# Last MLP tiles in another PSUM bank, row maxima in other steps and two units' leads, causal maxima masked on VectorE

**Trace summary.** One profiled execution on the slowest core, in us unless ns is written; L12 is line 12 of the kernel. 1 busy time (PEld: TensorE's weight loads), 2 busy tenths in 40 slices (PEclk: granted clock), 3 DMA queues, 4 the chain that ended last, 5 costly groups with the idle time before them and its releaser, 6 DMA issues.

```text
span 5398.7 us, 69019 instructions
## 1 busy us (share of the span) xinstructions
PE 4766.1 (88%) x25220; PEld 1891.7 (35%) x25220; DVE 2635.8 (49%) x5280; ACT 2287.3 (42%) x2869; POOL 919.6 (17%) x831
## 2 busy tenths in 40 slices
PE   5888888888888888888899988888885999999999
PEld 2333333333233333333444433333332333333333
DVE  5544445446666444444345565454431555545554
ACT  3444444445554434434444444444431433333332
POOL 0111111101110101101011111111000433333333
PEclk8999999999999999999999999999997999999999
DMA  1111111111111000001021121111101000000000
GB/s 56 36 38 45 36 46 43 38 60 61 62 67 49 33 29 34 29 28 37 29 74 57 57 71 40 49 42 34 34 28 67 1 12 12 12 12 1 12 12 9
DMA packets 152296, 201.67 MB, mean 37 GB/s; under 512 B 18993, under 2 KB 102321, under 8 KB 150706
## 3 DMA queue, kind: packets, MB, share of 16 engines
q1 hardware_dynamic: 151986, 197.31, 10.7%
HBM read 128.86 MB, written 68.42 MB: 37 GB/s over the span
## 4 chain that ended last, share of the span: by engine, by line
PE 70%; DVE 14%; issue 9%; ACT 5%; DMA 1%; DVEq 0%; SPq 0%; ACTq 0%; POOL 0%; POOLq 0%
PE psT L604 9%; PE small L554 7%; PE psT L680 7%; PE psT L688 7%; PE psO L625 6%; PE small L561 6%; PE psS L582 6%; PE psT L814 4%; DVE nmb L1043 4%; PE psT L610 3%; DVE out L1040 3%; ACT probs L871 3%; PE psT L554 2%; PE psT L779 2%; PE psO L829 2%
## 5 line engine op out<-in xcount | busy, mean ns | idle before, releaser
L871 ACT ACTIVATE probs<-psT 128x1024 f32<-128x1024 f32 (+3 forms) x1280 | 1158.9, 958 | 1206.0 <-PE psT L610 560.8
L1043 DVE TENSOR_REDUCE nmb<-psS 128x2 bf16<-128x1024 f32 (+3 forms) x768 | 839.3, 1093 | 675.4 <-PE psS L582 412.5
L604 PE MATMUL psT<-low 32*128 32x512 f32 (+3 forms) x5120 | 740.1, 621 | 149.5 <-DVE xe L1102 59.1
L582 PE MATMUL psS<-out 32*128 32x512 bf16 (+3 forms) x2560 | 484.9, 375 | 279.7 <-DVE nmb L1043 139.3
L1040 DVE CUSTOM_DVE_ANT_0 out<-psS,pens_sb 128x512 f32<-128x512 f32 x1024 | 665.8, 687 | 111.9 <-issue 84.7
L625 PE MATMUL psO<-probs,V 128*32 128x512 f32 (+3 forms) x5120 | 657.3, 586 | 1.0 <-ACT probs L871 1.0
L1209 DVE TENSOR_REDUCE parts<-psS 128x2 bf16<-128x1024 f32 x256 | 314.9, 1230 | 522.5 <-PE psS L801 522.5
L582 PEld LDWEIGHTS psS<-out 32*128 32x128 bf16 x2560 | 120.8, 91 | 1056.5 <-DVE nmb L1043 456.4
L981 ACT ACTIVATE probs<-psT 128x1024 f32<-128x1024 f32 x256 | 262.2, 1024 | 526.0 <-PE psT L817 526.0
L680 PE MATMUL psT<-out,W 128*128 128x512 f32 x768 | 387.4, 631 | 22.2 <-ACT out L893 22.2
L688 PE MATMUL psT<-W,gel 128*128 128x256 f32 x1536 | 378.4, 391 | 0.8 <-ACT gel L916 0.8
(11 more groups left out here) (152 smaller groups left out, 5077.2 us busy)
## 6 DMA issues: line engine op xcount, KB each, us to landing
o_mid<-out SPq DMA_DIRECT2D x160, 256.0 KB, 2.0
oN<-o_mid SPq DMA_DIRECT2D x160, 128.0 KB
oN<-r_mid SPq DMA_DIRECT2D x80, 256.0 KB
x_mid<-xe SPq DMA_DIRECT2D x40, 512.0 KB, 2.9
xw<-x_mid SPq DMA_DIRECT2D x36, 512.0 KB, 4.1
xe<-x_mid SPq DMA_DIRECT2D x36, 512.0 KB, 4.8
cT<-ctxT SPq DMA_DIRECT2D x20, 512.0 KB, 3.7
W<-wm SPq DMA_DIRECT2D x6, 1024.0 KB, 7.6
```

What stands on the lines that cost most here:

```text
L582: last = nc.tensor.matmul(psS[e][:, 0:n], Qb[rows_of(j), q, a, c, qt * P:(qt + 1) * P], Kb[rows_of(j), q, c, 0:n], start=True, stop=u.s != ...
L604: last = nc.tensor.matmul(psT[j][:, q0:S], Kf[rows_of(j), q, a, c, kt * P:(kt + 1) * P], Qf[rows_of(j), q, a, c, q0:S], start=True, stop=p ...
L871: nc.scalar.activation(probs[:, i % 2, two, q0:S], psT_all[:, two, q0:S], ACT.Exp, scale=float(DH) ** -0.5)\
L1043: nc.vector.tensor_reduce(nmb4[:, g % 2, qt, row:row + 33:32], psS_both[:, :, 0:n], AX, ALU.max)\
```

**Starting point.**

- median of three runs: 5414.97 us
- profiled execution, time / span: 5400.48 us / 5398.7 us
- TensorE matmul busy: 4766.1 us (88%), mean granted clock 0.965
- VectorE busy: 2635.8 us (49%)
- ScalarE busy: 2287.3 us (42%)
- GpSimd busy: 919.6 us (17%)

**Task.**

```python
# unit 0 (mask per batch, MLP), 1 (memory), 2 (mask SxS, MLP), 3 (causal), 4 (memory, MLP)
attn = softmax(where(mask, -inf, q @ k.T * scale))
x = x + (attn @ v) @ w_o + b_o
# after units 0, 2 and 4
x = x + gelu(layer_norm(x) @ w1 + b1) @ w2 + b2       # hidden size 1024
# unit 5, the last block: 16 heads of 64, no mask, no MLP
x = x + softmax((rms_norm(x) @ wq) @ (ctx @ wk).T) @ (ctx @ wv) @ wo
```

**Change tried.** The MLP's third and fourth token tiles go to `small` instead of `psT[3]`, as a new use `z`; their addition is split in two. The MLP's first product waits for each half of its input by itself. A unit that starts in an MLP body has 24 pairs of maxima ahead, others 16; `maxima_plan` says how many pairs stand before the scores, beside them and after the fills of each step. Some uses of `small` move. For the causal unit, two matmuls that added the triangle to `psS` go, and VectorE reads `tri_row`, a row of zeros with the triangle at its end, in the masked form of the maximum (two reductions and a memset in place of one reduction).

```diff
-LEAD = 8
-CUR_USES = {True: {"m1": 1, "m2": 15, "m3": 17}, False: {"m1": 1, "m2": 15, "m3": 21}}
+CUR_USES = {True: {"m1": 1, "m2": 11, "m3": 17}, False: {"m1": 1, "m2": 10, "m3": 21}}
-MLP_USES = {"h0": 18, "h1": 19}
+MLP_USES = {"h0": 18, "h1": 19, "z": 19.5}
-NXT_USES = {True: {"x0": 7, "x1": 8, "q0": 9, "k0": 16, "q1": 21, "k1": 23, "v0": 25, "m0": 27, "v1": 29},
+NXT_USES = {True: {"x0": 7, "x1": 8, "q0": 9, "k0": 16, "q1": 21, "m0": 22, "k1": 23, "v0": 25, "v1": 27},
+LEADS = {True: 24, False: 16}
+IN_BLOCK = 16
+def maxima_plan(mlp, out):
+    if mlp:
+        last = (1, 1, 0) if out > IN_BLOCK else (0, 0, 0)
+        return [(0, 0, 0)] + 8 * [(1, 0, 0)] + 3 * [(0, 0, 0)] + 4 * [last]
+    if out > LEADS[False]:
+        return 8 * [(1, 1, 0)] + 4 * [(1, 1, 1)] + 2 * [(1, 1, 0)] + 2 * [(1, 2, 1)]
+    return 16 * [(1, 1, 0)]
...
 def reads(s):
-    return 2 if s in MASKED else 1
+    return 2 if s in (*MASKED, CAUSAL) else 1
...
             def max_scores(place, u, i, k, ahead):
                     if ahead:
-                        pe.wait_ge(small_read, place.fills("nxt", "k0") + 2)
+                        pe.wait_ge(small_read, place.fills("nxt", f"k{c}") + 2)
...
-                                            start=True, stop=u.s != CAUSAL)
-                if u.s == CAUSAL:
-                    for e in range(2):
-                        last = nc.tensor.matmul(psS[e][:, n - P:n], identb[:], trib[:, 0, :], start=False, stop=True)
+                                            start=True, stop=True)
...
             def hidden(place, u, m):
                 for c in range(C):
+                    if m == 0:
+                        pe.wait_ge(small_read, place.fills("prev", f"h{c}") + 2)
...
             def from_hidden(place, u, t, part):
+                dst = psT[2] if t < 2 else small[:]
-                if t % 2 and part:
+                if t == 1 and part:
                     last.then_inc(sem["z_full"], 1)
+                if t == 3 and part:
+                    last.then_inc(small_full, 1)
...
             def body(place, prev, cur, nxt):
+                for i, (before, beside, after) in enumerate(place.body.maxima()):
...
+                    maxima(before)
                     if cur is not None:
-                            pe.wait_ge(sem["z_read"], count("z_read", prev, 2))
+                            pe.wait_ge(sem["z_read"], count("z_read", prev, 1))
                         exp_scores(place, cur, i)
...
             def maximum(u, i, k):
-                if u.s in MASKED:
+                if reads(u.s) == 2:
+                    penalty = tri_row[:, S - n:S] if u.s == CAUSAL else pens[:, 0, qt * S:(qt + 1) * S]
...
+                        nc.vector.tensor_tensor_reduce(junk[:, e, 0:n], psS[e][:, 0:n], penalty, 1.0, -3.0e38,
...
+            def mlp(place, u, nxt):
+                for n in range(IN_BLOCK):
+                    if nxt is not None:
+                        maximum(nxt, n // 2, n % 2)
+                    if n == 3 * IN_BLOCK // 4:
+                        take_hidden(place, u, 0)
+                take_hidden(place, u, 1)
```

More of the change, by code:

```diff
@@ L54 @@
 MLP_AFTER = 9
-CUR_USES = {True: {"m1": 1, "m2": 15, "m3": 17}, False: {"m1": 1, "m2": 15, "m3": 21}}
+CUR_USES = {True: {"m1": 1, "m2": 11, "m3": 17}, False: {"m1": 1, "m2": 10, "m3": 21}}
 Y_USES = {True: {"y0": 10, "y1": 12}, False: {"y0": 17, "y1": 19}}
-MLP_USES = {"h0": 18, "h1": 19}
+MLP_USES = {"h0": 18, "h1": 19, "z": 19.5}
 CTX_USES = {True: {"c0": 13, "c1": 14}, False: {"c0": 12, "c1": 12}}
-NXT_USES = {True: {"x0": 7, "x1": 8, "q0": 9, "k0": 16, "q1": 21, "k1": 23, "v0": 25, "m0": 27, "v1": 29},
+NXT_USES = {True: {"x0": 7, "x1": 8, "q0": 9, "k0": 16, "q1": 21, "m0": 22, "k1": 23, "v0": 25, "v1": 27},
             False: {"x0": 7, "x1": 9, "q0": 11, "k0": 13, "q1": 23, "m0": 25, "k1": 27, "v0": 29, "v1": 31}}
 COUNT_USES = {"w": 30}
-MASKS_AT = 15
+MASKS_AT = {True: 17, False: 15}
+LEADS = {True: 24, False: 16}
[7 more added lines that the diff above has]
+    return 16 * [(1, 1, 0)]
 X_STATS, X_NORMALISE = (2, 3), (5, 6)
@@ L97, in __init__, with maxima @@
             found += [(k, "nxt", u) for u, k in COUNT_USES.items()]
+        self.out = LEADS[False]
         self.uses = sorted(found, key=lambda f: f[0])
         self.order = {(who, u): i for i, (_, who, u) in enumerate(self.uses)}
+    def maxima(self):
+        n, steps = LEADS[self.mlp] if self.cur is not None else 2 * STEPS, []
+        for i, counts in enumerate(maxima_plan(self.mlp, self.out)):
+            if self.cur is None and i < STEPS // 2:
+                steps.append(([], [], []))
+                continue
+            step = []
+            for k in counts:
+                pairs = range(n, n + k)
+                n += k
+                step.append([divmod(at, 2 * STEPS) for at in pairs if at < 2 * STEPS or self.nxt is not None])
+            steps.append(tuple(step))
+            if self.mlp and i == MLP_AFTER:
+                n += IN_BLOCK
+        return steps
     def at(self, slot):
@@ L158, in schedule, with with_leads @@
     return out
-SCHEDULE = schedule()
+def with_leads(parts):
+    bodies = [body for _, part in parts for body, *_ in part]
+    for body, after in zip(bodies, bodies[1:]):
+        body.out = LEADS[after.mlp]
+    return parts
+SCHEDULE = with_leads(schedule())
 FILLS = sum(len(body.uses) * max(turns, 1) for turns, bodies in SCHEDULE for body, *_ in bodies)
@@ L204, in per_unit @@
         "s_full": 2 * STEPS, "s_read": 2 * STEPS * reads(s),
-        "f_full": FC * mlp, "f_read": FC * mlp, "z_full": 2 * mlp, "z_read": 2 * mlp,
+        "f_full": FC * mlp, "f_read": FC * mlp, "z_full": mlp, "z_read": mlp,
         "st_full": 2 * STEPS, "exp_done": 2 * STEPS,
@@ L345, in build @@
         trib = sb("trib", [P, 2, P], BF16)
+        tri_row = sb("tri_row", [P, S], BF16)
         trif = probs[:, 0, 0, 0:2 * P].rearrange("p (a n) -> p a n", a=2)
@@ L440, in store @@
                 dst = tokens(at_row(x_mid, u))
[L441 to L444, removed]
+                sp.wait_ge(small_read, place.fills("prev", "z" if u.s in MLP else "y1") + 2)
                 sp.dma_start(dst, xe[:]).then_inc(sem["x_out"], 16)
@@ L673, in fill, with hidden @@
                 last.then_inc(small_full, 1)
-            def hidden(u, m):
+            def hidden(place, u, m):
                 if m >= 2:
@@ L679, in hidden, with from_hidden @@
                 for c in range(C):
+                    if m == 0:
+                        pe.wait_ge(small_read, place.fills("prev", f"h{c}") + 2)
                     last = nc.tensor.matmul(psT[m % 2], W1[:, c, m * P:(m + 1) * P], hM[:, c, :], start=c == 0, stop=c == C - 1)
                 last.then_inc(sem["f_full"], 1)
-            def from_hidden(u, t, part):
+            def from_hidden(place, u, t, part):
                 if t == 0 and part == 0:
                     pe.wait_ge(sem["f_read"], count("f_read", u, FC))
+                dst = psT[2] if t < 2 else small[:]
                 for m in range(FC // 2 * part, FC // 2 * (part + 1)):
-                    last = nc.tensor.matmul(psT[2 + t // 2][:, (t % 2) * D:(t % 2 + 1) * D], gel[:, m, t * P:(t + 1) * P], W2[:, m, :],
+                    last = nc.tensor.matmul(dst[:, (t % 2) * D:(t % 2 + 1) * D], gel[:, m, t * P:(t + 1) * P], W2[:, m, :],
                                             start=m == 0, stop=m == FC - 1)
-                if t % 2 and part:
+                if t == 1 and part:
                     last.then_inc(sem["z_full"], 1)
+                if t == 3 and part:
+                    last.then_inc(small_full, 1)
             def mlp(place, u, cur, nxt):
@@ L697, in maximum_next @@
                         max_scores(place, nxt, n // 2, n % 2, True)
-                pe.wait_ge(small_read, place.fills("prev", "h1") + 2)
                 if cur is not None:
@@ L702, in mlp @@
                 for m in range(FC):
-                    hidden(u, m)
+                    hidden(place, u, m)
                     maximum_next(m)
@@ L708, in mlp, with maxima @@
                     for part in range(2):
-                        from_hidden(u, t, part)
+                        from_hidden(place, u, t, part)
                         maximum_next(FC + 2 * t + part)
             def body(place, prev, cur, nxt):
-                for i in range(STEPS):
-                    who, u, at = ("cur", cur, i + LEAD) if i < LEAD else ("nxt", nxt, i - LEAD)
-                    maxima = u is not None and (i < LEAD or not place.body.mlp)
+                units = (cur, nxt)
+                def maxima(pairs):
+                    for ahead, n in pairs:
+                        max_scores(place, units[ahead], n // 2, n % 2, ahead)
+                for i, (before, beside, after) in enumerate(place.body.maxima()):
                     late = place.body.at(2 * i + 1)
-                    if maxima:
-                        max_scores(place, u, at, 0, who == "nxt")
```

(55 more changed lines are left out.)

**Outcome.** New time over old: 0.971, so faster.

The kernel after took 5253.29 us (median of four runs, 5242.84 to 5260.82), the one before 5411.27 us beside it: a ratio of 0.971, 95% interval 0.9693 to 0.9727, or about 157 us less. The forecast was 5330 us.

A forecast was written before the change was run, and what follows sets the result against it. TensorE was taken to set the pace, idling mostly for VectorE to free a PSUM bank. Terms -55 - 12 - 38 - 45 + 46 + 17 + 10 = -77 us, likeliest -85 us, gave 5330 us, 8 times in 10 between 5275 and 5390.

The forecast's parts named there:

- its likeliest value: Whole kernel: -85 us, against a sum of -77 us, allowing for TensorE being slow for a moment after long waits.
- 55 + 12 = 67 us: MLP block's end: scores find their bank free, about -55 us; first MLP product starts on half its input, perhaps -12 us.
- 45 us saved: MLP bodies: with the maxima in other places, perhaps a fifth of 241 us of bank waits goes, -45 us.
- 46 us for the keys: Some 21 MLP bodies and two others: TensorE waits about 2 us for the second half of the keys, +46 us.
- 10 us for the rest: VectorE: more maxima beside additions and copies of the values, +10 us.
- -38 + 17 = -21 us: Causal unit: triangle products of 256 pairs go, about -38 us; VectorE's longer maxima, a third waited for, +17 us.
- The 60 us that the prediction feared: Causal stage: becomes bound by VectorE, +60 us; with a longer keys wait, +115 us, it ends near 5445 us.

**Why the prediction was right in direction and half the size.**

The change was predicted to gain 77 us by its sum and 85 us by its likeliest value; it gained 157 us (ratio 0.971), and the 5253.29 us measured lie 22 us below the predicted range.

**The main cause is the MLP's last tiles in the small bank, and the step that failed is the size of this term.** With that part alone (and the first MLP product waiting for each half of its input) the kernel took 5300.45 us against 5413.35 us, 111 us less by the ratio; it was sized at 55 + 12 = 67 us. The mechanism was the predicted one: VectorE's additions no longer hold up the scores. (The first addition comes behind the thirteenth of the sixteen maxima, since the code counts them from 0, and not behind the twelfth; the scores found their bank free all the same.) The saving in waits was also of the predicted size, as TensorE's idle time fell by 66.7 us: the 59.1 us behind the MLP and the 22.2 us before the first MLP product (put at 12) went, and 12.4 us of new waits for the small bank came, which had no term. What was missed is busy time. The same products kept TensorE busy for 46.1 us less (4766.1 to 4720.0 us), where the prediction allowed 8 us in the whole kernel for TensorE being slow after long waits.

Two things lie in these 46 us. The granted clock fell to its lower level within 9 us of the MLP block's end in 21 of 22 blocks before, for 75 us in all, and in none of the 22 with the tiles in the small bank; in one block the four mask products went from 1.89 to 1.04 us. Filling the wait with dead products kept the clock up behind all 22 blocks as well, which shows that the idle time made it fall. And the scores now start beside the last maximum's products (0.01 us behind them in the block read), so these products' 0.39 us are hidden too: the scores moved up by 3.15 us where the wait was 2.76 us. That is some 9 us over the 22 blocks, an estimate from one of them; 75 us at half the clock would be up to 37 us.

**A part of the change was not priced at all.** The prediction left out that the third row of maxima is transposed two steps earlier. Before, 41.0 us were spent in scores that waited for the subtraction of that row. With nothing but this moved, two numbers in a table, the kernel took 5371.55 us, 40 us less (ratio 0.9927). The row of 41.0 us is the fourth in the list of TensorE's waits before, right behind the three that were priced first, and no term of the prediction answers to it. This is the second step that failed, a term put at nothing without a reason.

**The maxima in other places were put at +11 us** (45 us saved, 46 us for the keys, 10 us for the rest), **and cost some 30 to 35.** A kernel with every part but these took 5219.98 us, 0.9645 of the kernel before, against 0.971 with them. The wait for the second half of the keys came as forecast: 51.8 us in 24 waits of at most 2.3 us, against 46 us in 23. The saving in waits for the score bank was larger than forecast, 95 us and not 45. What failed is the step from waits to time: the saved waits turned into waits for exponentials (28 us more) and for GpSimd's scaling (17.5 us), and into 19 us more of busy time on the same work, at a mean granted clock of 0.973 against 0.976. The loss lies in stage 4, 30 us in 857 us. There 25.7 us of waits for the score bank were saved, no more than in the other two MLP stages (32.4 and 28.1 us), while 13.2 of the 17.5 us for GpSimd and 12.9 of the 28 us for exponentials came there.

**The triangle was put at -38 + 17 = -21 us** and gave 14 us (5 to 22) alone. Its direction and rough size were right; in which stage the gain lies is not shown. In the profiled run with the triangle alone the causal stage took 542.2 us against 540.8: TensorE was busy for 24.7 us less there and idle for 26.1 us more, 18.1 us of it for the score bank. The 60 us that the prediction feared from VectorE setting the pace there did not come, and with the whole change the stage went from 540.8 to 524.1 us.

By the runs, the sum is 111 us for the bank, 40 us for the third row and 14 us for the triangle, less 35 us for the leads: 130 us of the 157. The three gains together gave 192 us and alone 165; why they give 27 us more together is open. In the profiled runs most of it lies in the causal stage, which was 2.1 us shorter with the tiles in the small bank alone, 2.7 us longer with the early third row alone, 1.4 us longer with the triangle alone, and 19.5 us shorter with all three. The mean granted clock, 0.965 before, was 0.974, 0.969 and 0.961 with one of the three and 0.976 with all, which leaves room for part of it, but no run separates it.

**What to carry to other kernels.**

When an in-order engine waits a few microseconds for another to empty a bank, price the removal by when its next work could start beside the work ahead of it, and add what the products behind the wait lose at the lower clock. Here waits that fell by 67 us net came with 46 us less of busy time, so the removal was worth more than the waits in the profile. Go through the list of waits from the top and ask of each whether any line of the diff moves its two ends apart: here a wait of 41.0 us, the fourth in the list, was worth nearly its full size and was passed over. Work moved away from where it waits is only gained if the new place has a free engine and inputs that are ready: 95 us of waits saved by the leads cost more than they brought.

**What the runs showed of the hardware.**

- Two bf16 products of 32 rows for one bank and float32 products of 32 rows for others started 0.01 us apart (2042.07 and 2042.08) when nothing made the second group wait.
- After 2.76 us of waiting TensorE's granted clock was at 1.2 GHz for the mask products, 1.89 us for four where they take 1.04 us; with the wait gone, or filled with dead products, they took 1.04 us. Waits of 2.5 to 2.8 us at this place were followed by the lower level in 21 of 22 blocks. The new wait for the keys, 2.0 to 2.3 us, was followed by it within 5 us in 13 of 24 cases: in one MLP body of stage 0 the mask products behind it took 1.89 us, in another 1.04 us. The Trainium skill, "TensorE: Matmul & The Clock Gate", section What's actually happening, describes a clock that is throttled by default and released by activity; these runs agree.
- A dead float32 product of 128x512 took 0.91 us (4.56 us for five, listed as ten), not the 0.5 us that the experiment had assumed.
- ScalarE's load of its table before the first exponentials behind the MLP took 1.28 us in both blocks shown (at 2108.85 before, 2043.95 with the bank alone), after ScalarE had idled for 23.99 and 20.04 us; it started only when the first scores were there, so it adds to whatever held them up.
